# Batch norm applied to transposed graphs, and ten result groups kept on chip

## The diff under test

Eight groups in DRAM become six, and ten stay on chip. In the last pass a graph's result is transposed by PE in four blocks of 128 features, so that features lie on the partitions; ScalarE (ACT) applies scale, shift and ReLU to three blocks with operands per partition, DVE applies scale and shift to the fourth. PE transposes the four blocks back, and DVE takes the maximum with zero and adds x1. GpSimd has no part in the pass, and the rows of coefficients are no longer made. The groups that stayed come first, then the six reloaded ones; x1 is loaded into twelve places, and the x1 of the last group is still there from the layer norm. The loops over the pass are unrolled. In the expert layer the buffer of squares shrinks from four graphs to two.

```diff
-    STORED = GROUPS // 2
+    STORED = 6
+    STAYED = GROUPS - STORED
+    assert STORED <= STAYED
 ...
-    outs = sb("outs", [N, G * (1 + GROUPS - STORED), D])
-    square = sb("square", [N, G, D])
+    outs = sb("outs", [N, STAYED, G, D])
+    square = sb("square", [N, 2, D])
 ...
-    coef_rows = (x1_in, h2)
     assert KC == G
-    x1_store = ew_hi[:].bitcast(F32), w_raw[:].bitcast(F32)
+    x1_places = ([ew_hi[:, e].bitcast(F32) for e in range(E)] + [ew_lo[:, e].bitcast(F32) for e in range(E)]
+                 + [h2[:], x1_in[:]] + [z[:].bitcast(F32).rearrange("p g c n -> p g (c n)") for z in (z_hi, z_lo)])
+    X1_PLACES = len(x1_places)
+    affine = sums[:, 0].rearrange("p a (c n) -> p a c n", c=KC)
 ...
+    ORDER = [*range(STORED, GROUPS), *range(STORED)]
+    LAST = ORDER.index(GROUPS - 1)
+    def place_of(q):
+        return outs[:, q if q < STAYED else q - STAYED]
+    LAG = 2
+    T_RING, D_RING, BACK_RING, AFFINE_RING = 3, 2, 3, 4
+    ACT_CHUNKS = 3
+    def t_ps(k):
+        return z_ps[:, (k % T_RING) // 2, (k % T_RING) % 2]
+    def d_ps(k):
+        return (z_ps[:, 1, 1], router_ps[:])[k % D_RING][:, 0:N]
+    def back_ps(k):
+        return (out_ps[:, 0], out_ps[:, 1], adjT_ps[:].rearrange("p k n -> p (k n)"))[k % BACK_RING]
 ...
+            def load_x1(q):
+                if q != LAST:
+                    sp.dma_start(x1_places[q % X1_PLACES], x1_dram[G * ORDER[q]:G * ORDER[q] + G].rearrange("g n f -> n g f")).then_inc(x1_chunk_loaded[q], 16)
+            def load_out(q):
+                sp.wait_ge(y_stored[q - STAYED], 16)
+                sp.dma_start(place_of(q), out_dram[G * ORDER[q]:G * ORDER[q] + G].rearrange("g n f -> n g f")).then_inc(out_chunk_loaded[q - STAYED], 16)
 ...
+            for q in range(X1_PLACES):
+                load_x1(q)
+            for q in range(STAYED, GROUPS):
+                if q + 2 < GROUPS:
+                    sp.wait_ge(y_ready, G * (q + 2 - X1_PLACES + 1))
+                    load_x1(q + 2)
+                load_out(q)
 ...
-            pool.wait_ge(rows_ready[1], E)
-            def round_of(n, stayed):
-                for s in range(RING):
-                    for g in range(G):
-                        e = pool.value_load(top1[0:1, bass.ds(graph_of(n, s, g, stayed), 1)], min_val=0, max_val=E - 1)
-                        pool.wait_ge(scaled, G * (RING * n + s) + g + 1)
-                        out = out_places(n, s, g, 1, stayed)
-                        nc.gpsimd.tensor_tensor(out, out, coef_rows[1][:, bass.ds(e, 1)], ALU.add).then_inc(shifted, 1)
-            for_rounds(pool, round_of)
 ...
+            act.wait_ge(coef_ready, 1)
+            def store_y(q):
+                act.wait_ge(y_ready, G * (q + 1))
+                act.dma_start(y[G * ORDER[q]:G * ORDER[q] + G].rearrange("g n f -> n g f"), place_of(q)).then_inc(y_stored[q], 16)
+            for k in range(B):
+                e = act.value_load(top1[0:1, G * ORDER[k // G] + k % G:G * ORDER[k // G] + k % G + 1], min_val=0, max_val=E - 1)
+                act.wait_ge(t_made, k + 1)
+                wait(act, back_made, k - AFFINE_RING + 1)
+                for c in range(ACT_CHUNKS):
+                    last = nc.scalar.activation(affine[:, k % AFFINE_RING, c], t_ps(k)[:, N * c:N * c + N], ACT.Relu,
+                                                bias=coef[:, 1, bass.ds(e, 1), c], scale=coef[:, 0, bass.ds(e, 1), c])
+                last.then_inc(act_applied, 1)
+                if k % G == G - 1 and k > G:
+                    store_y(k // G - 1)
+            store_y(GROUPS - 1)
 ...
-            for n in range(E):
-                dve.wait_ge(rows_made, n + 1)
 ...
-                        nc.vector.tensor_tensor(out, out, coef_rows[0][:, bass.ds(e, 1)], ALU.mult).then_inc(scaled, 1)
 ...
-                        nc.vector.scalar_tensor_tensor(out=out, in0=out, scalar=0.0, in1=x1_chunk(n, s, stayed)[:, :, g],
-                                                       op0=ALU.max, op1=ALU.add).then_inc(y_ready, 1)
 ...
+            dve.wait_ge(coef_ready, 1)
+            for k in range(B + LAG):
+                if k < B:
+                    e = dve.value_load(top1[0:1, G * ORDER[k // G] + k % G:G * ORDER[k // G] + k % G + 1], min_val=0, max_val=E - 1)
+                    dve.wait_ge(t_made, k + 1)
+                    wait(dve, back_made, k - AFFINE_RING + 1)
+                    for c in range(ACT_CHUNKS, KC):
+                        nc.vector.tensor_scalar(affine[:, k % AFFINE_RING, c], d_ps(k), coef[:, 0, bass.ds(e, 1), c],
+                                                coef[:, 1, bass.ds(e, 1), c], ALU.mult, ALU.add).then_inc(dve_applied, 1)
+                if k >= LAG:
+                    m = k - LAG
+                    q, g = m // G, m % G
+                    dve.wait_ge(back_made, m + 1)
+                    if g == 0 and q != LAST:
+                        dve.wait_ge(x1_chunk_loaded[q], 16)
+                    nc.vector.scalar_tensor_tensor(out=place_of(q)[:, g], in0=back_ps(m), scalar=0.0,
+                                                   in1=x1_places[q % X1_PLACES][:, g], op0=ALU.max,
+                                                   op1=ALU.add).then_inc(y_ready, 1)
 ...
             keep_clock_up(nc, pe, adjT_ps[:, 0], ident, 56)
-            pe.wait_ge(coef_ready, 1)
-            for n in range(2 * E):
-                if n >= ROW_BANKS:
-                    pe.wait_ge(rows_ready[0], n - ROW_BANKS + 1)
-                for c in range(KC):
-                    last = nc.tensor.transpose(row_ps(n)[:, 128 * c:128 * c + 128],
-                                               coef[:, n // E, n % E, c:c + 1].to_broadcast([128, 128]), ident[:])
-                last.then_inc(rows_made, 1)
+            pe.wait_ge(moment_summed, 2 * E)
+            for k in range(B + LAG):
+                if k < B:
+                    q, g = k // G, k % G
+                    if q >= STAYED and g == 0:
+                        pe.wait_ge(out_chunk_loaded[q - STAYED], 16)
+                    wait(pe, act_applied, k - T_RING + 1)
+                    wait(pe, dve_applied, k - D_RING + 1)
+                    for c in range(KC):
+                        to = t_ps(k)[:, N * c:N * c + N] if c < ACT_CHUNKS else d_ps(k)
+                        last = nc.tensor.transpose(to, place_of(q)[:, g, N * c:N * c + N], ident[:])
+                    last.then_inc(t_made, 1)
+                if k >= LAG:
+                    m = k - LAG
+                    pe.wait_ge(act_applied, m + 1)
+                    pe.wait_ge(dve_applied, m + 1)
+                    wait(pe, y_ready, m - BACK_RING + 1)
+                    for c in range(KC):
+                        last = nc.tensor.transpose(back_ps(m)[:, N * c:N * c + N], affine[:, m % AFFINE_RING, c], ident[:])
+                    last.then_inc(back_made, 1)
```

More of the change, by code:

```diff
@@ L562, in expert_layer @@
         sem, ("var_all_ready", "inv_std_ready", "coef_ready", "rows_made"))
-    rows_ready = [sem("rows0_ready"), sem("rows1_ready")]
+    t_made, act_applied, dve_applied, back_made, y_ready = map(
+        sem, ("t_made", "act_applied", "dve_applied", "back_made", "y_ready"))
+    x1_chunk_loaded = [sem(f"x1_chunk_loaded{q}") for q in range(GROUPS)]
+    out_chunk_loaded = [sem(f"out_chunk_loaded{q}") for q in range(STORED)]
+    y_stored = [sem(f"y_stored{q}") for q in range(GROUPS)]
     PE_ORDER = "Z0 Z1 J P0 P1 Z2 P2 Z3 P3 M"
@@ L603, in out_of @@
     def out_of(group, g, stays):
[L605 to L634, removed]
+        return outs[:, bass.ds(group - STORED if stays else group, 1), g].rearrange("p a f -> p (a f)")
+    ORDER = [*range(STORED, GROUPS), *range(STORED)]
[11 more added lines that the diff above has]
+        return (out_ps[:, 0], out_ps[:, 1], adjT_ps[:].rearrange("p k n -> p (k n)"))[k % BACK_RING]
     ROW_BANKS = 6
-    assert 2 * E - ROW_BANKS <= E
     def row_ps(n):
@@ L660, in body @@
                         wait(sp, out_copied, G * group + g + 1)
-                        sp.dma_start(out_dram[bass.ds(G * group + g, 1)].rearrange("g n f -> n (g f)"), outs[:, g]).then_inc(out_stored[g], 16)
+                        sp.dma_start(out_dram[bass.ds(G * group + g, 1)].rearrange("g n f -> n (g f)"), out_of(group, g, False)).then_inc(out_stored[g], 16)
             run(sp, body)
+            def load_x1(q):
[4 more added lines that the diff above has]
+                sp.dma_start(place_of(q), out_dram[G * ORDER[q]:G * ORDER[q] + G].rearrange("g n f -> n g f")).then_inc(out_chunk_loaded[q - STAYED], 16)
             sp.wait_ge(out_made, B)
@@ L668, in _ @@
                 sp.wait_ge(out_stored[g], 16 * STORED)
[L670 to L684, removed]
-                for s in range(RING):
-                    load_x1(n, s)
-                    if n >= ROUNDS:
-                        load_out(n, s)
+            for q in range(X1_PLACES):
[5 more added lines that the diff above has]
+                load_out(q)
             for stored in y_stored:
```

(12 more changed lines are left out.)

## The computation

```python
h = jnp.maximum(_layernorm(x), 0.0)
x = x + attention(h, adj, adj, Wq, Wk, Wv, Wo)              # x1
h = jnp.maximum(_layernorm(x), 0.0)
top1 = jnp.argmax(h.mean(axis=1) @ router_w + router_b, axis=-1)
out = jnp.einsum('bnm,bmk->bnk', adj, jnp.einsum('bnh,bhk->bnk', h, expert_w[top1]))
s, ss = segment_sum(out.sum(axis=1), top1), segment_sum((out * out).sum(axis=1), top1)
mean, var = s / cnt, ss / cnt - (s / cnt) ** 2              # per expert and feature
y = (out - mean[top1]) * rsqrt(var[top1] + 1e-5) * gamma[top1] + beta[top1]
return x + jnp.maximum(y, 0.0)
```

## Baseline

| | |
|---|---|
| time, median of 3 runs | 1625.91 us (1625.65 to 1627.64) |
| span of the profiled execution | 1624.5 us; its own time was not listed apart from the three |
| last matmul of the last expert product ends | 1452.5 us |
| scale and shift ready | 1466.4 us |
| last pass, first instruction | 1471.1 us |
| last store of y issued | 1619.8 us |

### Its profile

The page is one execution under the profiler, slowest core; times in us unless marked ns, Lnnn a source line. Parts: engine busy times, 40 slices in busy tenths (PEclk is TensorE's granted clock), DMA queues, the critical chain, the costliest instruction groups (busy, mean ns, idle before and its releaser), DMA issues. The chain is left out here.

```text
span 1624.5 us, 38099 instructions
## 1 busy us (share of the span) xinstructions
PE 1414.4 (87%) x10994; PEld 1211.5 (75%) x10995; DVE 1220.7 (75%) x2645; ACT 931.5 (57%) x2957; POOL 539.8 (33%) x593
## 2 busy tenths in 40 slices
PE   7999999999999999999999999998799999982000
PEld 6888888888888888888888888886577777772000
DVE  4777777777777777777777777776676667758998
ACT  4677676676766766766766766766455454520000
POOL 0222222223232232222232232222234344425655
PEclk9999999999999999999999999998799999996555
DMA  5955566655666545666555666545243322127963
GB/s 185 249 135 123 135 150 155 151 126 119 147 154 154 142 119 128 150 156 147 137 119 139 151 155 149 123 108 143 92 144 129 129 96 80 46 72 269 342 228 124
DMA packets 144864, 235.52 MB, mean 145 GB/s; under 512 B 17842, under 2 KB 34226, under 8 KB 144818
## 3 DMA queue, kind: packets, MB, share of 16 engines
q1 hardware_dynamic: 136370, 218.20, 51.7%
q10 hardware_dynamic: 8448, 16.78, 2.8%
HBM read 92.30 MB, written 41.94 MB: 83 GB/s over the span
## 5 line engine op out<-in xcount | busy, mean ns | idle before, releaser
L268 POOL TENSOR_TENSOR prob<-prob,norm 128x512 f32<-128x512 f32 x256 | 266.7, 1042 | 789.2 <-DVE norm L372 789.2
L301 ACT ACTIVATE prob<-logits,neg_max 128x128 f32<-128x128 f32 x1024 | 398.1, 394 | 70.0 <-DVE neg_max L361 69.9
L43 PE MATMUL bank<-hT_hi,w_hi 128*128 128x256 f32 x1024 | 303.6, 296 | 2.8 <-DVE hT_lo L405 2.5
L43 PE MATMUL bank<-hT_lo,w_hi 128*128 128x256 f32 x1024 | 291.3, 284 | 0.0
L43 PE MATMUL bank<-hT_hi,w_lo 128*128 128x256 f32 x1024 | 291.1, 284 | 0.0
L356 DVE SCALAR_TENSOR_TENSOR logits<-scores_ps,adj 128x512 f32<-128x512 f32 x256 | 176.7, 690 | 133.6 <-PE scores_ps L420 132.7
L308 ACT ACTIVATE probT<-probT_ps 128x512 f32<-128x512 f32 x256 | 152.7, 596 | 143.0 <-PE probT_ps L427 143.0
L43 PEld LDWEIGHTS bank<-hT_hi,w_hi 128*128 128x128 f32 x1024 | 197.2, 193 | 21.4 <-issue 19.2
L43 PEld LDWEIGHTS bank<-hT_lo,w_hi 128*128 128x128 f32 x1024 | 197.8, 193 | 0.0
L43 PEld LDWEIGHTS bank<-hT_hi,w_lo 128*128 128x128 f32 x1024 | 197.4, 193 | 0.0
L301 ACT ACTIVATION_READ_ACCUMULATOR prob<-logits,neg_max 128x1 f32 x1024 | 195.5, 191 | 0.0
(11 more groups left out here) (127 smaller groups left out, 2875.2 us busy)
## 6 DMA issues: line engine op xcount, KB each, us to landing
stack<-qk SPq DMA_DIRECT2D x768, 128.0 KB, 2.5
x_in<-in_x SPq DMA_DIRECT2D x32, 512.0 KB, 4.7
x_res<-in_x SPq DMA_DIRECT2D x64, 256.0 KB, 2.8
x_dram<-x_res SPq DMA_DIRECT2D x64, 256.0 KB, 2.8
x_in<-x_dram SPq DMA_DIRECT2D x32, 512.0 KB, 3.7
y<-outs ACTq DMA_DIRECT2D x16, 1024.0 KB, 5.2
out_dram<-outs SPq DMA_DIRECT2D x32, 256.0 KB, 2.0
w_hi<-x_dram SPq DMA_DIRECT2D x8, 1024.0 KB, 9.6
```

What stands on the lines that cost most here:

```text
L43: last = nc.tensor.matmul(out, a, b, start=(n == 0), stop=(n == len(terms) - 1))
L268: nc.gpsimd.tensor_tensor(prob[:, slot], prob[:, slot], norm[:, slot].unsqueeze(2).to_broadcast([N, R, N]), ALU.mult).then_inc(normed, 1)
L301: last = nc.scalar.activation(prob[:, slot, r], logits[:, slot, r], ACT.Exp, bias=neg_max[:, slot, r:r + 1], accum_out=row_sum[:, slot, r: ...
```

## Forecast, written ahead of the run

ACT was taken to set the last pass's pace: start 1466 + filling 2 + graphs 96 + last store 5 = 1569 us span, 1571 in time; a few us added gave 1575 us, 1559 to 1600 in 8 of 10 cases.

## Measured

Faster: a run takes 4.0% less time than it did.

| | before | after |
|---|---|---|
| time, median | 1626.78 us (1625.65 to 1628.62, 4 runs) | 1561.62 us (1559.98 to 1562.96, 4 runs) |
| span of the profiled execution | 1624.5 us | 1557.9 us (its own time 1559.98 us) |
| scale and shift ready | 1466.4 us | 1464.2 us |
| last pass, first instruction of DVE or ACT to the end of DVE's last | 1471.1 to 1619.7 us | 1465.1 to 1552.7 us |
| the same, per graph (64) | 2.32 us | 1.37 us |

The ratio is 0.9598, 95% interval 0.9584 to 0.9611: 65 us less. In the two profiled spans 66.6 us are gone: 61.0 of them in the pass (148.6 against 87.6 us), 3.8 between the coefficients and the pass's first instruction (4.8 against 1.0 us), as the rows are no longer made, and the remaining 1.8 in when the coefficients are ready (2.2 us earlier) less a slightly longer end.

What follows compares the result with a forecast made beforehand.

Steps and rivals of the forecast that it cites:

- 4 us set aside: On top of 1571 us in time: a few us added for nearby ACT and transfer limits and unrolled code, giving 1575.
- DVE and GpSimd hinder each other: Last pass before the change: DVE's first multiplication takes 0.69 us before GpSimd joins, against 1.6 later.
- DVE 1.0 us a graph: Changed last pass: DVE's last step about 0.7 us undisturbed, plus one 128x128 piece at an estimated 0.3 us.
- ACT 1.2 us, with the reading of the expert's number up to 1.5: Changed last pass, per graph: three 128x128 pieces of at most 394 ns; reading the expert's number may add 0.3 us.
- The likeliest case of 1.5 us: Changed last pass: ACT sets the pace, expected 1.2 to 1.6 us a graph, likeliest 1.5, 96 us for 64.
- 2 us of filling and 96 us: Changed last pass: filling the chain costs about 2 us, then 64 graphs take 96 us.
- PE 0.9 us, twice that if the clock halves: Changed last pass: eight transposes a graph take about 0.9 us, since sixteen took 1.91; twice that at half clock.
- The pass begins without the rows: Start of the last pass: at 1466.4 instead of 1471.1 us, once coefficients are there, because no rows are made.
- The transfers are a floor close by: Last pass: 37 MB of loads, reloads and stores at 380 to 395 GB/s, some 102 us, 1453 to 1555 at best.
- The way to the other side: Last pass: transposing, applying, transposing back, adding run serially, 0.5 + 1.2 + 0.5 + 0.7 us, about 1655 us; slower 0.03.

## Review

### Why the prediction was right

The forecast was 1575 us (1559 to 1600) by a pass paced by ACT; measured were 1561.62 us, near the lower end. The mechanism was the right one. That the number fell into the range is in part luck: the pace was sized too high, 1.5 us a graph against 1.21 for the first forty, and the waits for reloads and the slower end behind them, an estimated 10 us (the pass of 87.6 us less 64 times 1.21), had only 4 us set aside for them.

The main cause of the 65 us is that the last pass no longer pairs GpSimd's addition with DVE's multiplication. With that one addition left out of the old kernel, and nothing put in its place, the time fell from 1626.26 to 1573.95 us, and the multiplication from 1597 to 689 ns; with only the storage part of the change the time fell by 4.3 us. So leaving out one addition gave 52 of the 65 us; moving it to DVE gave almost nothing, 1623.54 against 1626.13 us. What the transposed pass brings is a place for the addition, ACT for three quarters and DVE for one, where it slows nobody's multiplication. Of the other 13 us, 3.8 are the rows that are no longer made; the rest was not separated.

Point by point:

- *DVE and GpSimd hinder each other.* Right, and the largest term. The trace before showed it at one spot, 0.69 us for the first multiplication and 1.6 afterwards; the run without the addition, and the one with the addition on DVE (688 ns), confirm it. In the trace before, the multiplication beside an addition of 1.45 us takes 1.75 us and ends 0.55 us behind it. The Trainium skill, "SBUF — State Buffer", section "Who interferes with whom", states that a DVE instruction with two SBUF inputs contends with a GpSimd instruction that reads SBUF, because its second input comes through the read interface that both share, and that the order of issue decides which of the two is blocked. The traces agree in kind: the multiplication starts second, and takes 0.9 us more than without the addition. After the change DVE's two operations each have at most one large operand in SBUF, and GpSimd is idle in the pass.
- *DVE 1.0 us a graph.* Right, 684 + 410 ns, though the block was sized at 300 ns.
- *ACT 1.2 us, with the reading of the expert's number up to 1.5.* Right up to 1520 us, at the lower end: the pace was 1.21 us. The forecast laid three durations end to end. One block takes longer than its 394 ns at most, 461 ns, but blocks follow every 0.36 us, 1.09 us a graph, and without the readings the pass went at 1.05 us. So the readings added at most some 0.16 us here, not 0.3. The likeliest case of 1.5 us was the mis-sized term: 2 us of filling and 96 us were forecast from the first instruction to the last step, 87.6 us were measured, with 7.3 us of waits for reloads in it.
- *PE 0.9 us, twice that if the clock halves.* Both came about. The clock stayed at the upper level (1.00) up to 1520 us, with PE busy 48.8 of 55 us, and ACT set the pace. It fell to the lower level (0.50 to 0.58) just behind a wait of PE for a reload, 2.5 us, and during the next, 4.8 us, and there PE set the pace, at 1.7 us a graph, for some five graphs. As the first of the two spots ended in the next wait for a reload, this cost an estimated 1.5 us.
- *The pass begins without the rows.* Right: first instruction 1.0 us behind the coefficients instead of 4.8.
- *The transfers are a floor close by.* Right: they run full at some 400 GB/s to about 1537 us, and PE waited 7.3 us for reloads. The 37 MB of the forecast are 37 transfers of 1.05 MB, 38.8 MB, which make the 102 us at 380 GB/s and 98 at 395. With two more groups (2.1 MB) to reload the kernel took 1567.18 us.
- *What was not seen:* the readings as a limit of their own. ACT and DVE read each graph's expert number before they start; the prediction gave this at most 0.3 us of ACT's time, and did not see that it can grow. Without the x1 loads no engine waited for reloads any more, yet the time stayed at 1564.14 us: ACT's reading took 0.47 us in the median from 1475 to 1500 us, where it had taken 0.29 with the loads. Without the readings as well the time fell to 1541.55 us. The slow end of the changed kernel fits this: behind 1540 us the reading took 0.41 us in the median, and a group of four graphs 5.45 us, as without the x1 loads (5.44 to 5.49 us behind 1518 us).
- *The way to the other side,* one step after the other at 2.9 us a graph, did not come about: the buffers between the engines hold graphs enough for a pace of 1.05 us, as the run without x1 loads and readings shows.

### What to carry to other kernels

Before an elementwise operation is given to GpSimd to relieve DVE, compare DVE's duration of the same shape with and without GpSimd beside it: here the help more than doubled the time of DVE's own operation, 689 to 1597 ns. When a stage is halved, list the limits that lie just below, with a time for each (here transfers, ACT, and a scalar read in an engine's queue): taking away the x1 loads alone showed nothing at all, and together with the readings 20 us. For engines that work one after the other, use the interval between instructions in a row, not the duration of one.

### What the runs showed of the hardware

- Reading one number from SBUF into a register took ACT's queue 0.29 us in the median while loads of x1, reloads and stores ran together (401 to 408 GB/s), and 0.47 us, at most 1.8, in the same stretch (1475 to 1500 us) without the loads of x1. So it was longer beside less traffic; this was not expected and its cause is open.
- Loads and stores together ran at 401 to 408 GB/s for 70 us. The Trainium skill, "DMA: Bandwidth & Descriptors", section "Where 436 GB/s comes from", gives about 358 GB/s, a core's share of HBM, as what binds transfers between HBM and SBUF, and in the same note a measured 425 GB/s for one large transfer. This trace, with one core at work, shows more than 358, and the measurement decides.
- One block of 128x128 with scale and shift per partition took 461 ns on ACT and 410 ns on DVE, against 394 ns for the exponential on ACT with one such operand.
